# Attention in two rounds on 64-row pairs, with half-size projections and shared experts in round two

**Profile.** One profiled execution on the slowest core, in us unless ns is written; L12 is line 12 of the kernel. 1 busy time (PEld: TensorE's weight loads), 2 busy tenths in 40 slices (PEclk: granted clock), 3 DMA queues, 4 the chain that ended last, 5 costly groups with the idle time before them and its releaser, 6 DMA issues.

```text
span 2620.0 us, 37754 instructions; the slowest of 8 cores (2584.5 to 2620.0 us)
## 1 busy us (share of the span) xinstructions
PE 2366.4 (90%) x13280; PEld 1021.0 (39%) x13280; DVE 812.4 (31%) x1082; ACT 1347.6 (51%) x1431; POOL 317.2 (12%) x320
## 2 busy tenths in 40 slices
PE   3779999999999999999999899698998989995999
PEld 2424334342433334242334344344444444442434
DVE  4612333233333333233575111121121212212431
ACT  3569999999999999999752110111111111110110
POOL 1000000000000100003111500111111111112310
PEclk9789999999999999999999999899999999997999
DMA  7794573909998599007229945526153341469951
GB/s 189 212 132 59 60 86 30 109 11 107 109 110 96 55 107 109 9 1 145 82 78 150 203 81 183 197 78 249 32 193 133 127 195 33 148 103 202 178 138 57
DMA packets 170144, 299.78 MB, mean 114 GB/s; under 512 B 44768, under 2 KB 101104, under 8 KB 166512
## 3 DMA queue, kind: packets, MB, share of 16 engines
q0 software_dynamic: 134448, 207.98, 48.7%
q1 hardware_dynamic: 35520, 89.40, 10.7%
HBM read 619.23 MB, written 119.01 MB: 282 GB/s over the span
## 4 chain that ended last, share of the span: by engine, by line
PE 79%; DMA 13%; issue 3%; DVE 3%; ACT 1%; POOL 1%; DVEq 0%; ACTq 0%; SPq 0%; POOLq 0%
PE psS L663 12%; PE psO L674 12%; PE psO L680 8%; PE psGU L801 7%; PE psD L816 7%; PE psGU L794 6%; PE psP L641 6%; PE psD L762 5%; DMA wuS<-swu 5%; PE psGU L740 4%; DMA wuR<-wub,widx 4%; PE psGU L747 4%; PE psP L646 4%; DMA cqp<-cq 3%; PE psX L694 2%
## 5 line engine op out<-in xcount | busy, mean ns | idle before, releaser
L923 ACT ACTIVATE PT<-psS,consts 128x1024 bf16<-128x1024 f32 x1024 | 1112.4, 1117 | 111.0 <-PE psS L663 101.0
L935 ACT ACTIVATE gs_sb<-psGU 128x512 bf16<-128x512 f32 (+1 forms) x205 | 118.1, 577 | 803.5 <-PE psGU L794 457.4
L663 PE MATMUL psS<-QTp,KTp 64*128 64x512 bf16 x2048 | 400.7, 387 | 9.3 <-ACT PT L923 1.7
L674 PE MATMUL psO<-PT,Vp 128*128 128x512 bf16 x1024 | 400.5, 391 | 6.9 <-DVE osb L1030 6.0
L680 PE MATMUL psO<-PT,Vp 128*128 128x512 bf16 x1024 | 389.8, 381 | 6.7 <-DVE osb L1032 6.7
L794 PE MATMUL psGU<-wgR,xsT 128*128 128x512 bf16 (+1 forms) x936 | 207.2, 365 | 65.2 <-DVE xsT L1104 49.6
L801 PE MATMUL psGU<-wuR,xsT 128*128 128x512 bf16 (+1 forms) x936 | 210.9, 370 | 22.2 <-DMA wuR<-wub,widx 22.2
L740 PE MATMUL psGU<-xn2T,wgS 128*128 128x512 bf16 x704 | 173.8, 392 | 58.6 <-DMA wuS<-swu 58.6
L663 PEld LDWEIGHTS psS<-QTp,KTp 64*128 64x128 bf16 x2048 | 101.4, 93 | 320.8 <-issue 280.0
L1040 DVE RECIPROCAL invl<-osb 64x512 f32<-64x512 f32 x64 | 214.2, 3347 | 2.0
L1091 DVE TENSOR_TENSOR prodN<-psGU,gs_sb 128x512 bf16<-128x512 f32 (+1 forms) x117 | 75.7, 647 | 397.9 <-PE psGU L801 395.3
(11 more groups left out here) (155 smaller groups left out, 1774.7 us busy)
## 6 DMA issues: line engine op xcount, KB each, us to landing
wgb<-wg POOLq DMA_DIRECT2D x8, 2816.0 KB, 47.0
wub<-wu POOLq DMA_DIRECT2D x8, 2816.0 KB, 73.8
wdb<-wd POOLq DMA_DIRECT2D x8, 2816.0 KB, 96.4
xst<-xf SPq DMA_DIRECT2D x32, 512.0 KB, 6.2
wgS<-swg POOLq DMA_DIRECT2D x22, 512.0 KB
wuS<-swu POOLq DMA_DIRECT2D x22, 512.0 KB
wdS<-swd POOLq DMA_DIRECT2D x4, 2816.0 KB, 33.5
xsd<-zt SPq DMA_DIRECT2D x1, 9984.0 KB, 46.9
```

The lines of the kernel that those rows point to most:

```text
L663: mm = pe.matmul(psS[g % 2][:, h * 512:(h + 1) * 512], KTp[b][rows, kt * 128:(kt + 1) * 128], QTp[b][rows, c * 512:(c + 1) * 512], start=T ...
L674: mm = pe.matmul(psO[:, 0:512], Vp[b][:, kt, 0:128], PT[:, g % NPT, 0:512], start=(kt == 0), stop=(kt == SPC - 1))
L923: act.activation(PT[:, g % NPT, :], psS[g % 2][:], AF.Exp, bias=C_M12, scale=0.125).then_inc(s_exp, 1)
```

**Timings so far.**

- time, median of 3 (lowest, highest): 2623.61 us (2618.21, 2623.81)
- the profiled execution: time / span: 2621.75 us / 2620.0 us
- PE / ACT / DVE / POOL busy: 90% / 51% / 31% / 12%
- spans of the cores: 2584.5 to 2620.0 us
- granted clock of the cores: 0.968 to 0.974
- chain that ended last: PE 79%, DMA 13%, issue 3%, DVE 3%
- software DMA queue q0: 207.98 MB

**Computes.**

```python
def circulant(x, c, b):                       # D = 1024
    return irfft(rfft(x) * rfft(c), n=D) + b
def attn(x):                                  # (4, 4096, 1024), 16 heads of 64
    Q, K, V = (circulant(x, c, b) for c, b in ((wq_c, wq_b), (wk_c, wk_b), (wv_c, wv_b)))
    P = softmax(einsum('bqhd,bkhd->bhqk', Q, K) * 64 ** -0.5)
    return circulant(einsum('bhqk,bkhd->bqhd', P, V).reshape(x.shape), wo_c, wo_b)
def ffn(x):                                   # E = 8 experts, top 2, F = 1408; shared width 2816
    w, i = top_k(softmax(x @ gate_w.T), 2);  w = w / (w.sum(-1) + 1e-20) * 2.5
    y = sum over the two experts of w * ((silu(x @ w_gate[e]) * (x @ w_up[e])) @ w_down[e])
    return y + (silu(x @ sw_gate) * (x @ sw_up)) @ sw_down
x = x + attn(layernorm(x))
x = x + ffn(layernorm(x))
```

**Change tried.** Each circulant matrix has the form [[A, B], [B, A]] in halves of 512. The sum of both halves of x is multiplied by A + B and the difference by A - B; the two results, added and subtracted, give the two halves of the output. So one 512 x 512 pair of products serves head pairs p and p + 4. Projected K, Q and V go to DRAM and are loaded for each stage. Attention runs in two rounds of 1,024 queries (16 stages of 64 steps). Each product in it, and of the jobs between its steps, is a pair of 64-row products into two PSUM banks. A table of jobs, made ahead, says how many pairs each step carries: in round one the projections, in round two output projections, transposes, logits and the shared experts of tokens 0 to 1,023. Their silu is made with tanh. GpSimd forms the sums and differences. Shared weights are put in DRAM as bf16, in the order in which they are read, and are loaded by SyncE's queue. After attention come the shared experts of tokens 1,024 to 1,535, the routed blocks (with another order in a block and of the weight buffers), and the shared experts of the last 512.

```diff
+    for T in range(4):
+        add("OP", (T,), 8, 4, 3)            # kind, args, pairs, pairs in a step, free steps after it
...
+    for ft in range(8, NFS):
+        add("GU", (0, ft), 16, 4, 2)
+    for d in range(4):
+        add("DN", (0, d // 2, d % 2), 44, 3, 2)
+    for ft in range(NFS):
+        add("GU", (1, ft), 16, 4, 2)
...
+            def half_pair(x, lo, hi, start, stop):
+                (oA, lA, rA), (oB, lB, rB) = (hi, lo) if x else (lo, hi)
+                pe.matmul(oA, lA(LO), rA(LO), start=start, stop=stop, tile_position=(0, 0))
+                return pe.matmul(oB, lB(HI), rB(HI), start=start, stop=stop, tile_position=(64, 0))
+            def job_pair(m, q):
+                if q == 0: pe.wait_ge(s_bgE, m)             # one job in PSUM at a time
+                x, y = q // h, q % h
+                if NCROSS[m] and x % 2 and y == 0:
+                    pe.wait_ge(s_bgX, CX[m] + x // 2 + 1)   # the two row halves change banks
+                elif kind == "GU":
+                    mm = half_pair(x, (bgA[:], lambda r: wS[r, v % 2, 0, y, :], lambda r: xn2T[r, y, cols]),
+                                   (bgB[:], lambda r: wS[r, v % 2, 1, y, :], lambda r: xn2T[r, y, cols]),
+                                   x == 0 and y == 0, x == 1 and y == NDT - 1)
...
-                mm = pe.matmul(psO[:, 0:512], Vp[b][:, kt, 0:128], PT[:, g % NPT, 0:512],
-                               start=(kt == 0), stop=(kt == SPC - 1))
-                pe.matmul(psO[:, 512:1024], Vp[b][:, kt, 64:192], PT[:, g % NPT, 512:1024],
-                          start=(kt == 0), stop=(kt == SPC - 1)).then_inc(s_pv, 1)
+            def values(g, x):
+                if x == 0: pe.wait_ge(s_exp, g + 1)
+                else: pe.wait_ge(s_pvX, g + 1)
+                if (kt + x) % 2 == 0:
+                    pe.matmul(A, vA[LO], pA[LO], start=start, stop=stop, tile_position=(0, 0))
+                    mm = pe.matmul(B, vB[HI], pB[HI], start=start, stop=stop, tile_position=(64, 0))
+                else:
+                    pe.matmul(B, vB[LO], pB[LO], start=start, stop=stop, tile_position=(0, 0))
+                    mm = pe.matmul(A, vA[HI], pA[HI], start=start, stop=stop, tile_position=(64, 0))
+                mm.then_inc(s_pv if x else s_pvX, 1)
...
+            for g in range(NSTEPX):
+                    values(g - 1, 0)
+                for m, q in AT_STEP[g][:mid]: job_pair(m, q)
+                    scores(g + 2)
+                    values(g - 1, 1)
+                for m, q in AT_STEP[g][mid:]: job_pair(m, q)
...
+            def differ(t):                                  # GpSimd, one for each of 32 token tiles
+                gp.tensor_tensor(sdv[:, t % 2, 0:512], xst[:, t % 8, 0:512], xst[:, t % 8, 512:1024], ALU.add)
+                gp.tensor_tensor(sdv[:, t % 2, 512:1024], xst[:, t % 8, 0:512], xst[:, t % 8, 512:1024],
+                                 ALU.subtract).then_inc(s_sd, 1)
+            def est_out(m):                                 # GpSimd, after each projection job of round one
+                lo, hi = tmp[:, m % 2, 0:512], tmp[:, m % 2, 512:1024]
+                for e, op in enumerate((ALU.add, ALU.subtract)):
+                        gp.tensor_tensor(estk[:, u % 4, :], lo, hi, op).then_inc(s_ev, 1)
+            def front_out(f, kind, n):                      # VectorE, 20 of them, f = 0 to 19
+                dve.tensor_scalar(ta[:], A, bAB[:, 0, w, 0:1], None, ALU.add).then_inc(s_f0t, 1)
+                dve.scalar_tensor_tensor(dst[0], B, bAB[:, 1, w, 0:1], ta[:], ALU.add, ALU.add)
+                dve.scalar_tensor_tensor(dst[1], ta[:], bAB[:, 1, w, 0:1], B, ALU.subtract,
+                                         ALU.subtract).then_inc(s_f0E, 1)
...
+                act.activation(th[:], Gc[:], AF.Tanh, scale=0.5).then_inc(s_th, 1)
...
-            for i in range(2 * NFS):
-                shared_unit(0, i)
-            for d in range(16):
-                shared_down(0, d, d % 8, d // 8)
+            for v in range(NFS):
+                pe.wait_ge(s_wT[v % 6], 32 * (v // 6 + 1))
+                shared_unit(v, wT[:, v % 6, 0], wT[:, v % 6, 1], 0)
+            for d in range(8): ...                          # down products, 22 each
             for j in range(NBLK):
                 routed_unit(j, 0)
                 if j: turn_products(j - 1, 2)
                 routed_unit(j, 1)
-                if j: routed_down(j - 1)
                 turn_products(j, 0)
+                if j + 1 < NBLK: turn_slots(j + 1)
                 routed_unit(j, 2)
+                if j: routed_down(j - 1)
                 turn_products(j, 1)
-                if j + 1 < NBLK: turn_slots(j + 1)
-            for i in range(2 * NFS): shared_unit(1, i)
-            for d in range(16): shared_down(1, d, d // 2, d % 2)
+            for v in range(NFS): shared_unit(UB + v, wL[:, v % 6, 0], wL[:, v % 6, 1], 1)
+            for d in range(8): ...                          # down products, 22 each
```

More of the change, by code:

```diff
@@ L31, with plan, add @@
 UNIT = ((0, 4), (4, 8), (8, NFT))
-NSTR = (NBLK + 1) // 2
 NTHR = OWN // BLK
[L34 to L43, removed]
+LO, HI = slice(0, 64), slice(64, 128)
+PO = (0, 4, 1, 5, 2, 6, 3, 7)
+SPC, SPS, SPR = 32, 64, 512
+NS = 16
+NSTEP = NS * SPS
+NRUN = NSTEP // SPC
+NPT = 5
+NF0 = 20
+WD_PIECES = ((0, 6), (6, 12), (12, 17), (17, 22))
+def plan():
+    jobs = []
+    for pp in range(1, NPP):
+        for j in range(20):
+            first = 128 * (pp - 1) + 1 + (61 * j) // 10
+            if j < 8:
+                jobs.append(("K", (pp, j), 8, first, 2))
+            elif j < 12:
+                jobs.append(("Q", (pp, j - 8), 8, first, 2))
+            else:
+                jobs.append(("V", (pp, j - 12), 32, first, 8))
+    jobs.append(("BV", (), 8, 448, 2))
+    t = SPR + 1
+    late = {}
+    def add(kind, args, pairs, per, gap):
+        nonlocal t
+        jobs.append((kind, args, pairs, t, per))
+        t += -(-pairs // per) + gap
+    for T in range(4):
+        add("OP", (T,), 8, 4, 3)
+    t += 12
+    for T in range(4):
+        add("TR", (T,), 8, 8, 2)
+    add("LG", (0,), 32, 8, 2)
+    for ft in range(6):
+        add("GU", (0, ft), 16, 4, 2)
+    for T in range(4, 8):
+        add("OP", (T,), 8, 4, 3)
+    for ft in range(6, 8):
+        add("GU", (0, ft), 16, 4, 2)
+    for T in range(4, 8):
+        add("TR", (T,), 8, 8, 2)
+    add("LG", (1,), 32, 8, 2)
+    for ft in range(8, NFS):
+        add("GU", (0, ft), 16, 4, 2)
+    for d in range(4):
+        add("DN", (0, d // 2, d % 2), 44, 3, 2)
+    for ft in range(NFS):
+        add("GU", (1, ft), 16, 4, 2)
+    for d in range(4):
+        add("DN", (1, d // 2, d % 2), 44, 3, 2)
+    t = max(t, NSTEP - 16)
+    for T in range(8, 12):
+        add("OP", (T,), 8, 4, 3)
+    return jobs
@@ new lines, with op_index @@
+JOBS = plan()
+NJ = len(JOBS)
+JF = [j[3] for j in JOBS]
+JE = [j[3] + -(-j[2] // j[4]) - 1 for j in JOBS]
+JX = {(j[0],) + tuple(j[1]): m for m, j in enumerate(JOBS)}
+NSTEPX = JE[-1] + 2
+AT_STEP = [[] for _ in range(NSTEPX + 40)]
+for _m, _j in enumerate(JOBS):
+    for _q in range(_j[2]):
+        AT_STEP[JF[_m] + _q // _j[4]].append((_m, _q))
+NR0 = 60
+def op_index(T):
+    return JX[("OP", T)]
+RST_AT = [JE[JX[("OP", 4 * b + 3)]] + 6 for b in range(3)]
+NORM_AT = [RST_AT[T // 4] + 2 + T % 4 for T in range(12)]
@@ new lines @@
+GUJ = [JX[("GU", v // NFS, v % NFS)] for v in range(2 * NFS)]
+LAST = max(NORM_AT[11], JE[-1], NSTEP + 16) + 8
+NCROSS = [0 if j[0] in ("TR", "LG") else 4 if j[0] == "V" else 1 for j in JOBS]
+CX = [sum(NCROSS[:m]) for m in range(NJ)]
+SETS = [0] * 3 + [1, 0] * 17 + [0] * 2
+NA = SETS.count(0)
+LISTED = [SETS[:j].count(b) + NA * b for j, b in enumerate(SETS)]
+NTH = [SETS[:j].count(b) for j, b in enumerate(SETS)]
+BEFORE = [max([i for i in range(j) if SETS[i] == b], default=None) for j, b in enumerate(SETS)]
@@ L47 @@
+LAST1 = max(j for j in range(NBLK) if SETS[j])
 XSEQ = [("S", 0)]
@@ L185, in build_program @@
[L185 to L221, removed]
+            return nc.alloc_sbuf_tensor_at(name, shape, dtype, offset=M0 + offset)
+        KTp = [at(f"KTp{i}", [128, SEQ], BF16, 8192 * i) for i in range(2)]
+        Vp = [at(f"Vp{i}", [128, NTF, 192], BF16, 16384 + 12288 * i) for i in range(2)]
@@ new lines, in build_program @@
+        QTp = [at(f"QTp{i}", [128, 1024], BF16, 40960 + 2048 * i) for i in range(2)]
+        PT = at("PT", [128, NPT, 1024], BF16, 45056)
+        osb = at("osb", [128, 2, 1024], F32, 55296)
+        invl = at("invl", [128, 2, HALF], F32, 63488)
+        Nb = at("Nb", [128, 1024], F32, 67584)
+        sT = at("sT", [128, HDT, 1024], BF16, 71680)
+        dT = at("dT", [128, HDT, 1024], BF16, 79872)
+        xst = at("xst", [128, 8, D], F32, 45056)
+        xnst = at("xnst", [128, 4, D], BF16, 77824)
@@ L263, in build_program @@
+        with ExitStack() as c1:
+            psT = [c1.enter_context(nc.psum_tensor(f"psT{i}", [128, D], BF16)) for i in range(2)]
```

(269 more changed lines are left out.)

1647 lines of the change are left out of this document (907 added, 740 removed).

**Estimate beforehand.** The prediction took TensorE and ScalarE, both almost full, to bound attention. Front 145, attention 1,230, tail 1,000 and hand-overs 10 summed to 2,385 us, range 2,300 to 2,500 us.

**Outcome.** Change in run time: +2.9%.

The changed kernel takes 2702.22 us (median of 4, 2684.74 to 2733.72), the kernel before 2623.33 us in the same measurement. The ratio is 1.0286, 95% interval 1.021 to 1.0362. The ratio, like the times of the experiments, leaves out executions in which one die (four cores) ran longer at a lower granted clock, as in the one of 2733.72 us, and takes in a fifth of 2699.21 us.

What follows compares the result with a forecast made beforehand.

Steps and rivals of the forecast that it cites:

- round one: First half of attention: halved projections leave TensorE below the exponential except in V jobs; 512 steps of 1.135 us, 580 us.
- round two: Second half of attention: 2,688 pairs, 590 us at 0.22 us, beside 570 us of exponentials; imperfect blending makes 650 us.
- the step that failed: Attention, first to last exponential: both rounds together forecast at 1,230 us, against 1,221 us before.
- The pair of 64 rows: TensorE in attention: with everything in 64-row pairs, a pair was to cost about 0.22 us.
- the 0.1 us: After score products in attention: extra time to the next start, read as the change between row layouts, expected to go.
- the slow way that I had named: Attention: 64-row pairs cannot hide weight loads, each costs 0.32 us, kernel about 2,700 us; chance of slower 0.07.
- The front: Time before the first exponential: forecast at 145 us, 15 more than before.
- GpSimd's additions: In the front: 32 sums and differences on GpSimd, 2.4 us each, part of the 15 us more.
- VectorE's passes: In the front: three VectorE passes for each of 20 projections, part of the 15 us more.
- The tail: Time after the last exponential: forecast to fall from 1,269 us to about 1,000 us.
- the shared weights: In the tail: most of TensorE's 59 us wait for wuS goes, as weights arrive as bf16 in whole rows.
- xsT: In the tail: the reordered routed block may win back half of the 50 us before xsT.

**Why the prediction was wrong.**

**The main cause.** The kernel became slower because attention grew by 267 us, where 9 were forecast: TensorE stands still for transfers. The change puts stores and loads between the products of attention: projected K, Q and V go out and come back, x1 goes out and back, and each gate and up job needs shared weights (the tile wS) that SyncE's queue loads two jobs ahead. All of them share the DMA engines with the 24 transfers that turn the routed experts' weights to bf16, and the DMA waits stop TensorE. On one core attention took 1,221 us before and 1,474 us after the change; with the 24 transfers issued after attention it took 1,295 us, and the 124 us that TensorE had waited there for wS were gone. The kernel before takes 1,218 us with the same transfers moved, 3 less: the cost is not in the transfers but in waiting on memory beside them.

**Attention, the step that failed.** I reckoned 1,230 us for the two rounds from TensorE's pairs and the exponentials alone; there was no term for a transfer that a job waits for. On that core round one took 647 us (forecast 580) and round two 827 us (forecast 650). With the expert transfers out of attention they took 616 and 679 us, so 65 us of the 244 us over the forecast are there without them: the cost of the rounds themselves was set too low as well. Of the 253 us over before, 179 went with the expert transfers, and the remaining 74 with 824 of the 1,056 shared pairs: with both gone attention took 1,219 us. Of the 179 us, the waits for wS and for tmp (through which projections leave) are 144 (123.8, and 61.5 - 41.0). Another 24 are longer products: the same 10,804 products kept TensorE busy for 1,175 us at a mean granted clock of 0.92, and for 1,152 us at 0.97 with the expert transfers away. The last 11 are not assigned. Both windows, first to last exponential (us from and to, length, PE busy, PEclk, DMA share, GB/s):

```profile
184.90:1659.10 1474.20, 1175.32 (x10804) 0.92 0.80 152
...
185.70:1480.40 1294.70, 1151.74 (x10804) 0.97 0.43 120
```

On the slowest core of the changed kernel, a stretch at a low clock, one ahead of a wait and one in it:

```profile
1180.00:1190.00 10.00, 10.00 (x78) 0.81 0.16 52
1290.00:1300.00 10.00, 10.00 (x96) 1.00 1.03 160
1330.00:1340.00 10.00, 0.00 (x0) 0.50 1.02 170
```

In the wait it is 0.50, the 1.2 GHz level. At 1180 us it is 0.81 with TensorE busy all the time, and a pair takes 0.26 us instead of 0.21. The Trainium skill, "TensorE: Matmul & The Clock Gate", in its note on the peak-current limiter, says that dense products on three cores of a die take the whole die to 13/16 of the clock. The 0.81 of this stretch is that figure, and from 1140 to 1280 us all four cores of this die stood at 0.80 to 0.83. But in the same 140 us the four cores of the other die stood at 0.95 to 0.98 with more products each (1,090 to 1,140, against 1,015 to 1,044) in less busy time (124 to 131 us, against 136 to 137), and with the expert transfers out of attention the cores looked at (2, 4 and 7) ran at 0.99. So there the limit did not set in, and the measurement decides. The second die has such stretches at other times (0.83 from 920 to 1020 us on core 4). What starts them is open. The one from 1140 to 1280 us can have cost a core of the first die 27 us at most (140 x 0.19).

**The pair of 64 rows, nearly right.** I said that a pair would cost 0.22 us and that the 0.1 us beyond it before the change was the change of row layout. Start to start in the changed kernel:

```profile
301.93 0.40 PE L1058 MATMUL psS<-QTp,KTp 64*128 64x512 bf16 x2
302.26 0.37 PE L1085 MATMUL psO<-PT,Vp 64*128 64x512 bf16 x1
...
302.47 0.37 PE L1085 MATMUL psO<-PT,Vp 64*128 64x512 bf16 x1
```

A value pair takes 0.21 us, so weight loads hide, and the slow way that I had named (0.32 us for every pair) did not come about. It would have given about 2,700 us, and the kernel took 2,702; that is a coincidence, as the time went elsewhere. But from the score pair to the next start pass 0.33 us also here, all in 64-row products: in a step without a job the second half of the values waits for the first half's completion. Where job pairs stand between the halves, the next pair starts 0.21 us after the score pair (1290.41 and 1290.62 us), which is in line with the reading of the 0.1 us. Where ScalarE is the limit this wait should cost nothing; it was not tried apart.

**The front, undersized.** I gave it 15 us more, from GpSimd's additions and VectorE's passes; it grew by 55. The additions were sized well (two of 1.27 us a tile, where I had 2.4 us for both), and they did not hold up the rest by their own length: GpSimd itself waited 60 us for ScalarE. They do slow VectorE: its operation on 128x1 elements took 0.14 us while GpSimd stood idle and up to 1.23 us beside its additions, 16 us more than before over the 32 tiles. How much of that lengthens the front was not tried. Cutting one VectorE pass of three gave 11 us. The chain of waits of the changed kernel shows the rest as a row of short steps in series:

```profile
107.80 0.67 DVE KTp L1506
...
109.42 0.75 DVE estk L1505
...
112.33 0.68 DVE Vp L1494
113.01 0.60 DVE bst L1520
...
114.61 0.30 ACT m_ssq L1300
```

VectorE writes out three projections before it turns to the next tile's statistics (bst); ScalarE, which now also empties the transposes, waits for them, and TensorE for ScalarE, 75.5 us in all. That these hand-overs are the rest is read from the trace and was not tried.

**The tail, right in its sum.** 1,000 us forecast, 1,011 us measured. Its terms were less good: TensorE still waits 38 us for the shared weights (32.6 for wL, 5.8 for wT) where I had taken most of 59 us away, and 31 us for wdT, the weights of the down products. In exchange the 50 us that it had waited for xsT, the routed blocks' transposed input, went entirely, where I had given half. That the sum came out within 11 us is in part luck.

**Why slower.** Front +55, attention +267 and tail -258 make the +64 us between the two profiled spans. The shared-expert products left the tail, which became shorter by 258 us as a whole; 824 of the 1,056 cost attention 75 us once the expert transfers were away.

**What to carry to other kernels.**

Before work is moved under a stage that is bound by compute, list what it must load and store there and who waits for it, and set that against the transfers which already run in that stage: they cost nothing as long as nobody waits for memory, and 179 us once somebody does. A queue that works in order passes one slow landing on to all lines behind it, so it is worth trying to put loads that TensorE needs ahead of waits for stores, or to give them more depth than two (neither was tried here). An engine's program order is no clock: transfers that are "planned" for a step go out in a pile unless something waits for that step, and with one wait in front of each the changed kernel took 2619 and 2641 us, 0.6% more than the kernel before instead of 2.9%.

**What was not expected of the hardware.**

- Moving 24 transfers that write 2,816 KB each changed the old attention by 3 us (1,221 to 1,218), although the share of the DMA engines was 1.04 from 600 to 800 us beside it.
- A VectorE operation on 128x1 elements, m_negms in the front, took 145 ns on average before and 649 ns after. In the changed kernel it took 0.14 us while GpSimd stood idle (at 49.68 and 71.39 us) and 1.16 us while GpSimd ran its 128x512 additions (at 53.67 and 75.38 us).
- The granted clock stood at 0.81 for 140 us of nearly unbroken work on one die, at 0.95 to 0.98 on the other die in the same 140 us, and at 0.99 in a run with more products in the same time.
